# Rotary factors of the later blocks moved from VectorE to ScalarE and GpSimd, and the third split moved behind a negation

### What does this kernel compute?

```python
q = proj(Wq, bq, query).reshape(b, HD, H, n)     # query = layernorm(x); b = 8 blocks, d = 128, n = 256
k = proj(Wk, bk, key).reshape(b, HD, H, n)       # key = value = ctx_2048; H = 16 heads, HD = 8
v = proj(Wv, bv, value).reshape(b, HD, H, n)
q = rope(q)   # t * freqs[0] + rotate_half(t) * freqs[1]
k = rope(k)
scores = jnp.einsum('bdhn,bdhm->bhnm', q, k) / np.float32(np.sqrt(HD))
prob = jax.nn.softmax(scores, axis=-1)
x = jnp.einsum('bhnm,bdhm->bdhn', prob, v)
out = jnp.einsum('oi,bin->bon', Wm, x.reshape(b, d_model, n)) + bm[None, :, None]
```

### Which lines change?

The `q` and `k` banks of blocks 3 to 7 are taken out of PSUM by ScalarE with the bias (Identity activation, two of 128 x 256 each) instead of by VectorE, and GpSimd multiplies them by the rotary factors (two instructions of 128 x 512) before its addition. The banks that ScalarE frees are counted on a semaphore of their own, `turned_in`; waits on `misc_free` are renumbered by `vector_frees`. ScalarE's first and second split come one pair later. GpSimd's third split comes behind the negation of the second half of the maxima. The sequence of SyncE and the order of TensorE are the same.

```diff
@@ -224,6 +224,7 @@
         delta_done = sem("delta_done")
         result = sem("result")
         gap_done = sem("gap_done")
+        turned_in = sem("turned_in")
         egap_done = sem("egap_done")
         const_ready = sem("const_ready")
         zeros_out = sem("zeros_out")
@@ -373,6 +374,20 @@
                     A_AT[use_] = A_END
                     A_END += banks_of(use_)
 
+        ALIGNED = max(A_AT[use_] for use_ in A_AT if use_[0] in ("q", "k")) + 1
+        ACT_BANKS = sorted(A_AT[use_] for use_ in A_AT if use_[0] in ("q", "k"))
+
+        def vector_frees(u):
+
+            return u + 1 if u >= ALIGNED else u + 1 - len([x for x in ACT_BANKS if x <= u])
+
+        def wait_bank(eng, u):
+
+            if u in ACT_BANKS:
+                eng.wait_ge(turned_in, ACT_BANKS.index(u) + 1)
+            else:
+                eng.wait_ge(misc_free, vector_frees(u))
+
         def first_use(start, uses, steps, flags, b):
 
             if isinstance(b, int):
@@ -531,7 +546,7 @@
                              mT[:, half, :]).then_inc(mrow_in[half], 16)
 
             def rows_at(b, half):
-                max_rows(b, half, A_AT["maxT", b, half] + 1)
+                max_rows(b, half, vector_frees(A_AT["maxT", b, half]))
 
             sp.wait_ge(fill_out, 16 * 2 * SETS)
             first_to_dram()
@@ -736,7 +751,8 @@
             def a_use(use, bank, u):
 
                 kind, b = use[0:2]
-                pe.wait_ge(misc_free, u - 3 + banks_of(use))
+                for bank_use in range(u - 3, u - 3 + banks_of(use)):
+                    wait_bank(pe, bank_use)
                 if kind == "max":
                     if use[2] % 4 == 0:
                         pe.wait_ge(stack_in[b % SETS][use[2] // 4], 32 * (b // SETS + 1))
@@ -1147,6 +1163,16 @@
                 nc.scalar.copy(vt[b % 2][:, :, :, 8:16], misc(u)[:, 0:D].rearrange("m (a h d) -> m a h d", a=2, d=HD)
                                ).then_inc(v_taken, 1)
 
+            def take_turned(use, ten):
+
+                u, b = A_AT[use], use[1]
+                act.wait_ge(misc_full, u + 1)
+                act.wait_ge(qk_ready, b + 1)
+                for r in range(2):
+                    last = nc.scalar.activation(rope_ab[:, r, ten, :], misc(u)[:, r * D:(r + 1) * D], ACT.Identity,
+                                                bias=cols[:, 2 * ten + r:2 * ten + r + 1])
+                last.then_inc(turned_in, 1)
+
             act.dma_start(cols[:], t["cols"]).then_inc(w_in, 16)
             act.dma_start(ctx_all[:, 0, :], t["ctx"][0]).then_inc(ctx_in[0], 16)
             act.dma_start(eye[:], t["eye"]).then_inc(eye_in, 16)
@@ -1183,11 +1209,13 @@
                     if b in (5, 6) and k in (1, 6):
                         first = 16 * (b - 5) + 8 * (k // 6)
                         zero_rows(first, min(8, TILES - first))
-                    if b + 3 < NB and k == 4:
-                        first_parts(b + 3)
+                    if b + 3 < NB and k in (1, 3):
+                        take_turned(("q" if k == 1 else "k", b + 3), k // 3)
                     if b + 1 < NB and k == 5:
                         take_values(b + 1)
                     if b + 3 < NB and k == 5:
+                        first_parts(b + 3)
+                    if b + 3 < NB and k == 6:
                         second_parts(b + 3)
 
 
@@ -1389,7 +1417,15 @@
                 last.then_inc(o2_ready, 1)
 
             def negate_at(b, half):
-                negate(A_AT["max", b, 4 * half + 3] + 2, half)
+                negate(vector_frees(A_AT["max", b, 4 * half + 3] + 1), half)
+
+            def turn(b):
+
+                for ten in range(2):
+                    pool.wait_ge(turned_in, 2 * (b - 3) + ten + 1)
+                    both = rope_ab[:, :, ten, :]
+                    steps.then(nc.gpsimd.tensor_tensor(both, both, rope[:], ALU.mult))
+                add_factors(nc.gpsimd)
 
             rotate(PRO_AT["q", 1] + 1)
             rest(1, 1)
@@ -1407,14 +1443,16 @@
                 if b + 1 < NB:
                     negate_at(b + 1, 0)
                 if b + 3 < NB:
-                    rotate(A_AT["k", b + 3] + 1)
+                    turn(b + 3)
                     rest(b + 3, (b + 3) % 2)
                     if b + 4 < NB:
-                        pool.wait_ge(misc_free, PRO_AT["q", 2] + 1 if b == 0 else A_AT["q", b + 2] + 1)
+                        if b:
+                            wait_bank(pool, A_AT["q", b + 2])
                         normalize(b + 4)
-                    third(b + 3, (b + 3) % 2)
                 if b + 1 < NB:
                     negate_at(b + 1, 1)
+                if b + 3 < NB:
+                    third(b + 3, (b + 3) % 2)
             divide(NB - 1)
 
             nc.gpsimd.memset(ones16[:], 1.0)
@@ -1603,11 +1641,6 @@
                         dve.wait_ge(neg_done, 2 * (b - 1) + use[2] // 4 + 1)
                     for s in range(2):
                         row_max(use[2], s, misc(u + s))
-                elif kind == "q":
-                    dve.wait_ge(qk_ready, b + 1)
-                    factors(0, bank)
-                elif kind == "k":
-                    factors(1, bank)
                 elif kind == "maxT":
                     if b:
                         dve.wait_ge(mrow_in[use[2]], 16 * b)
@@ -1627,7 +1660,10 @@
                     if spot == 6 and b:
                         flip_back(b - 1)
                     for use in a_uses(b, spot):
-                        a_use(use, misc(A_AT[use]), A_AT[use])
+                        if use[0] not in ("q", "k"):
+                            a_use(use, misc(A_AT[use]), A_AT[use])
+                        elif A_AT[use] + 1 == ALIGNED:
+                            nc.vector.drain().then_inc(misc_free, len(ACT_BANKS))
                     if spot == 2 and b == NB - 1:
                         bn_stats_of(0, 4)
                     if spot == 6 and b == NB - 1:
```

### Where does the old version spend its time?

How to read it: one execution, slowest core, us unless ns; L and a number is a source line. 1 busy time by engine, 2 the same in 40 slices (tenths; PEclk the granted TensorE clock), 3 DMA queues, 4 the chain that set the end, 5 groups by cost and what they waited for, 6 DMA issues and landing times.

```text
span 422.0 us, 7267 instructions
## 1 busy us (share of the span) xinstructions
PE 307.7 (73%) x2650; PEld 190.7 (45%) x2650; DVE 291.6 (69%) x777; ACT 164.6 (39%) x260; POOL 99.4 (24%) x194
## 2 busy tenths in 40 slices
PE   4166978878867688999645999233868866787896
PEld 3122434434433336566524899111534543453444
DVE  6968788988988655534038565176697797676893
ACT  1203456556655652333122776001544454160101
POOL 1224345535522201006700211374100001000000
PEclk9855799999999957999886999755798699595998
DMA  7592366775787340002350475734455655500011
GB/s 249 169 264 87 103 207 170 232 237 146 223 252 222 111 159 2 0 0 75 111 164 26 159 238 172 240 108 142 129 159 148 198 156 180 176 2 2 1 50 50
DMA packets 76387, 58.19 MB, mean 138 GB/s; under 512 B 5056, under 2 KB 73152, under 8 KB 76352
## 3 DMA queue, kind: packets, MB, share of 16 engines
q1 hardware_dynamic: 66688, 42.68, 33.6%
q10 hardware_dynamic: 8128, 10.85, 8.2%
q0 software_dynamic: 1536, 4.20, 3.2%
HBM read 32.87 MB, written 24.64 MB: 136 GB/s over the span
## 4 chain that ended last, share of the span: by engine, by line
PE 39%; DVE 26%; DMA 14%; issue 6%; SPq 5%; POOL 4%; ACT 3%; another core or an unknown queue 2%; DVEq 0%; POOLq 0%
DVE mx L1527 7%; DMA stack_scratch<-parts 4%; PE psum L690 4%; PE psum L791 4%; PE psum L941 3%; PE psum L802 3%; PE psum L953 3%; PE psum L639 3%; PE psum L654 2%; DMA qstk<-mT 2%; PE psum L675 2%; PE psum L970 2%; PE psum L1088 2%; DVE rope_ab L1516 2%
## 5 line engine op out<-in xcount | busy, mean ns | idle before, releaser
L1527 DVE TENSOR_REDUCE mx<-psum 128x2 f32<-128x512 f32 x128 | 81.1, 682 | 14.7 <-PE psum L654 13.3
L1129 ACT ACTIVATE prob<-psum 128x1024 f32<-128x1024 f32 x64 | 63.9, 1023 | 46.1 <-PE psum L675 46.1
L1303 ACT ACTIVATE prob<-psum 128x1024 f32<-128x1024 f32 x32 | 32.6, 1024 | 30.4 <-PE psum L901 30.4
L654 PE MATMUL psum<-kstk,qstk 64*128 64x256 bf16 x256 | 27.8, 299 | 21.9 <-DVE mx L1527 12.2
L690 PE MATMUL psum<-prob,vt 128*32 128x256 f32 x512 | 38.2, 412 | 4.7 <-ACT prob L1129 3.7
L457 POOL TENSOR_TENSOR parts<-qk_rest,parts 128x256 bf16<-128x256 f32 (+1 forms) x15 | 13.5, 903 | 68.4 <-ACT parts L1278 64.7
L675 PE MATMUL psum<-qstk,kstk 64*128 64x256 bf16 x256 | 26.3, 293 | 1.2 <-DMA qstk<-mT 1.1
L654 PEld LDWEIGHTS psum<-kstk,qstk 64*128 64x128 bf16 x256 | 9.9, 98 | 35.3 <-DVE mx L1527 23.9
L690 PEld LDWEIGHTS psum<-prob,vt 128*32 128x32 f32 x512 | 16.9, 115 | 14.4 <-issue 5.7
L917 PE MATMUL psum<-prob,vt 128*32 128x128 f32 x512 | 22.8, 303 | 0.2 <-ACT prob L1303 0.2
L901 PE MATMUL psum<-qstk,kstk 64*128 64x128 bf16 x256 | 14.0, 237 | 10.7 <-DMA qstk<-stack_scratch 10.7
(11 more groups left out here) (240 smaller groups left out, 621.3 us busy)
## 6 DMA issues: line engine op xcount, KB each, us to landing
qstk<-stack_scratch SPq DMA_DIRECT2D x32, 256.0 KB, 4.0
kstk<-stack_scratch SPq DMA_DIRECT2D x30, 256.0 KB, 4.2
stack_scratch<-parts SPq DMA_DIRECT2D x23, 192.0 KB, 2.2
prob<-sorted_x SPq DMA_DIRECT2D x15, 256.0 KB, 3.1
stack_scratch<-parts SPq DMA_DIRECT2D x25, 128.0 KB, 2.2
sorted_x<-zero_row ACTq DMA_DIRECT2D x3, 1024.0 KB, 5.0
wup<-in_wup ACTq DMA_DIRECT2D x4, 640.0 KB, 4.7
wdn<-in_wdn ACTq DMA_DIRECT2D x4, 640.0 KB, 5.9
```

What stands on the lines that cost most here:

```text
L654: last = nc.tensor.matmul(banks[s][:, nb * D:(nb + 1) * D], qstk[par][rows, pair, nb * P:(nb + 1) * P], kstk[par][rows, pair, :], start=Tr ...
L1129: nc.scalar.activation(prob[(b * PAIRS + k) % 3][:], exp_buf(k).rearrange("p a n -> p (a n)"), ACT.Exp, scale=SCALE).then_inc(exp_done, 1)
L1303: nc.scalar.activation(prob[k % 2][:], exp_buf(k).rearrange("p a n -> p (a n)"), ACT.Exp, scale=SCALE).then_inc(exp_done, 1)
L1527: nc.vector.tensor_reduce(mx[:, half, :, 4 * s + p4:4 * s + p4 + 1], bank.rearrange("n (b m) -> n b m", b=2), AX_X, ALU.max).then_inc(misc ...
```

### How fast was the old version?

| what | value |
|---|---|
| median of 3 runs | 419.56 us (419.48 to 420.17) |
| the profiled execution | 423.71 us, its span 422.0 us |
| TensorE busy | 307.7 us (73%) |
| VectorE busy | 291.6 us (69%) |
| ScalarE busy | 164.6 us (39%) |
| GpSimd busy | 99.4 us (24%) |
| granted TensorE clock over the span | 0.85 |

### Faster or slower?

Run time went up by 3.5%.

The changed kernel took 437.69 us (median of 10 runs, 432.57 to 444.12), the kernel before 419.86 us (median of 10 runs, 416.71 to 426.13). The ratio is 1.0346, with a 95% interval of 1.0287 to 1.0406: the change made the kernel 3.5% slower. Executions of one kernel differ by up to 3%: the medians are of all of them, a ratio with its interval compares only those within 1.5% of the fastest of their kernel (so it need not be the quotient of the medians), and both profiled executions are slower ones. The profiled execution of the changed kernel took 440.45 us, its span is 438.7 us.

A forecast was written before the change was run, and what follows sets the result against it. It took the first attention's repeating block, VectorE nearly full, as the bound; a gain of at most 7 us is used up by late maxima, leaving +0.6 us in four blocks, +2.4 us: 422.0 us, range 414.5 to 427.5.

The forecast's parts named there:

- which transfer comes last: SyncE, first attention: second half of the maxima, behind six writes of the parts, issued near 106.4 instead of 103.31 us.
- the cost of a block: Repeating block of the first attention: +0.6 us in each of four blocks, +2.4 us, nothing left of the gain.
- a landing 1.7 us late: Transfer of the second half of the maxima: lands 1.7 us later, about 1.1 us of it covered.
- The transfer was put at 4.5 us: Second half of the maxima, issue to landing: 4.5 us taken; 2.02 us alone, 2.8 us needed to keep the pace.
- slack in other blocks: First attention: with the saved VectorE work, said to cover about 1.1 us of the late landing.
- the gain from VectorE: First attention: two factor multiplications a block leave nearly full VectorE, ScalarE frees the two PSUM banks; at most 7 us.
- The ceiling of 1.47 us a block: Block 5, which projects nothing, as limit of the gain: 1.47 us a block, 7 us over blocks 0 to 4.
- the two multiplications of 1.28 us: GpSimd, ahead of the first split: two more multiplications of 1.28 us each, named as added work.

### Why was the prediction wrong?

The prediction was slower, 422.0 us, in a range of 414.5 to 427.5 us. The kernel took 437.69 us: the direction was right and the size far too small.

**The main cause of the outcome** is the third split moved behind the second negation. Alone, in the kernel before, it took 438.87 us against 419.99 us (ratio 1.0411, 1.0324 to 1.0498), as much as the whole change (437.69 us against 419.86 us, ratio 1.0346). SyncE issues the second half of the negated maxima behind the six writes of the projected parts, and these wait for the third split. So the writes and the maxima come about 3 us later against the negation (3.16 us for the maxima), while 1280 KB of expert weights are being loaded. In the kernel before TensorE used this half 6.0 us after its issue, and the transfer took 5.83 us (issued at 73.25 us, loads in flight): there was next to nothing to spare. In the changed kernel the transfer took 4.86 to 5.77 us, no more than that, but came too late, and TensorE stood 17.0 us in all for the maxima instead of 0.9 us (3.0 us of it in the fifth block, beside 1024 KB of zero rows in place of the weights).

In these runs it took both a late issue and a bulk transfer in flight. With the third split late in the kernel before and the loads moved from pair 1 to pair 4, the late second halves stopped TensorE for 0.2 us in all. That kernel still took 428.38 us against 419.99 us (ratio 1.0225, 1.0133 to 1.0318), since the moved loads now met the first halves (9.8 us of waiting in all). The changed kernel with the loads at pair 4 took 424.79 us against 420.28 us (four runs, no interval). Writes that are slow but in time are not the cause: with the loads put beside the writes in the kernel before, the ratio was 0.9983 (0.9928 to 1.0037), though the 128 KB writes took 5.3 us to land instead of 2.1 us.

**Right: which transfer comes last.** The prediction said that the second half of the maxima would be issued 3.05 us later against the negation and would then hold up TensorE. From the end of the negation to the issue there were 1.17 us before (102.14 to 103.31) and 4.33 us after (116.78 to 121.11), 3.16 us more. It put all weight on SyncE's order, though, and that was too narrow: with the maxima sent ahead of the parts the kernel still took 439.44 us, as the stacks then came late and the next maxima behind them.

**Wrong step: the cost of a block, +0.6 us predicted, +4.8 us measured** (20.25 against 15.47 us in block 3). Over the four blocks behind the first one that is +2.4 us predicted and +19.9 us measured (81.4 instead of 61.5 us). The +0.6 us was a landing 1.7 us late, less 1.1 us covered by the saved VectorE work and by slack. What it had wrong:
- The transfer was put at 4.5 us; it took 5.33 us in block 3 (4.86 us the time before). 0.8 us of the error. The only transfer with loads in flight whose landing the trace before showed took 5.83 us, and there was no reason to go below it when more traffic was to be added.
- The work from the scores of pair 4 to the end of the second negation was taken to become shorter, since VectorE is relieved. It took 8.03 us before (94.11 to 102.14) and 10.38 us after (106.40 to 116.78), 2.35 us of the error. Two rows tell why, the windows over this stretch, before and after (us, then PE, PEld, DVE, ACT and POOL busy, granted clock):

```profile
94.10:102.15 8.05, 6.42 (x81) 3.16 (x80) 7.36 (x15) 6.32 (x8) 6.02 (x13) 1.00 0.59 154
```

```profile
106.40:116.80 10.40, 8.70 (x80) 4.57 (x80) 6.66 (x12) 6.07 (x8) 4.14 (x10) 0.72 0.37 104
```

TensorE does the same work in 8.70 us busy instead of 6.42 us. It had stood idle for 3.31 us waiting for the maxima, and after that the four score matmuls took 0.61 us instead of 0.39 us. The granted clock of the stretch is 0.72 instead of 1.00, a mixture of its two levels, 1.2 and 2.4 GHz: the lower one at the start of the stretch, the upper one at its end.

```profile
106.40:109.40 3.00, 3.00 (x28) 1.54 (x28) 1.47 (x3) 1.02 (x1) 1.13 (x1) 0.50 0.52 156
...
112.30:116.80 4.50, 2.80 (x41) 1.24 (x40) 3.90 (x7) 4.02 (x6) 3.01 (x9) 1.00 0.03 5
```

So a wait of 3.3 us went with another 2.3 us of matmul time right behind it. The prediction had no term for that. The relief of VectorE (7.36 to 6.66 us busy) was worth nothing there.
- These stretches close a loop: 10.38 us of work, 4.33 us to the issue, 5.33 us to the landing, 20.0 us together and 0.1 us until TensorE starts. The loop leaves no gap, so slack in one block pays nothing back in the next. The 1.1 us that the prediction took off for VectorE's saved work and "slack in other blocks" were no saving. With the three errors the sum comes out: 0.6 + 0.8 + 2.35 + 1.1 is 4.85 us, against 4.8 us measured.

**Half right: the gain from VectorE.** The ceiling of 1.47 us a block from the block without projections assumed that no other engine would take the place of VectorE. With the factor work moved alone, both orders as before, the kernel took 425.45 us against 420.63 us (ratio 1.0179, 0.9966 to 1.0393): no gain was measured even without the late split, and a loss is not established either. ScalarE waited 12.7 us for GpSimd's sum before the first split, where it had waited 3.7 us before, GpSimd's busy time in a block was 10.0 us instead of 7.6 us, and TensorE waited 11.2 us for ScalarE's exponentials instead of 3.7 us. The prediction named the two multiplications of 1.28 us and then left them out of the sum.

**Missed: the other order.** The prediction did not price the first and second split one pair later. In the changed kernel with the third split put back they are what remains beside the factor work: 430.36 us against 419.99 us (ratio 1.0222, 1.0157 to 1.0287), with 16.0 us of TensorE's waiting on the negation, which GpSimd does behind the third split, where the factor work alone left 4.4 us. What they cost in time is not told apart from the factor work, whose ratio alone was 1.0179. With the third split late they cost nothing that shows: putting them back left the changed kernel at 437.16 us.

The writes are issued by SyncE, the loads by ScalarE, and they slowed each other: the 192 KB writes took 5.0 us to land instead of 2.1 us, the two 640 KB loads 5.4 and 6.7 us instead of 4.7 and 5.9 us. The Trainium skill, page "DMA: Bandwidth & Descriptors", section "Issuing engines are not separate DMA queues", states that DMAs from different engines run on the same 16 DMA engines and interleave; by that rule a queue of their own does not shield the writes from the loads, and this case's trace agrees.

### What carries over to other kernels?

Before moving an instruction later on an engine that "has room", follow what it releases: here a 1.2 us split that nobody computes with for a whole block gated 768 KB of writes, a small transfer queued behind them, and then TensorE. Where a small transfer is already seen to take 5.8 us instead of 2.0 us because a bulk load is in flight, price any delay of it at that latency, compare it with the time from its issue to its use (6.0 us here), find when the bulk load starts, and ask which other transfer meets it if either is moved. And once a wait of some us stops TensorE in every turn of a loop, add the lower clock of the stretch behind the wait.

### What did the runs show of the hardware?

- A transfer of 12 KB took 1.9 to 2.1 us alone, 4.5 to 5.9 us with the expert weights in flight, and 6.1 to 7.2 us where the stacks had just been read back as well; writes of 64 to 192 KB took 1.8 to 2.1 us without the weights and 5.0 to 5.7 us beside them.
- Slow writes as such were free: 5.3 us instead of 2.1 us for the 128 KB ones and 2.7 us for the 192 KB ones left the time at a ratio of 0.9983. Writes that were slow and started 3 us later relative to the negation went with a loss of 4%.
- After 3.31 us of idle TensorE the granted clock was 0.50 for the next 3.0 us and 0.72 over the next 10.4 us, and four matmuls of 64x256 took 0.61 us instead of 0.39 us. With the third split alone moved, after 3.18 us of idle, the first four still took 0.39 us and the next four, 2.57 us on, 0.61 us.
- GpSimd multiplied 128 x 512 f32 by 128 x 512 f32 in 1.3 us (two in 2.60 us), where VectorE had taken both the bias and the factors of a bank, two of 128 x 256, in 0.87 us.
